# VectorE's order of four early steps, and 152 dummy matmuls in TensorE's early waits

## The diff under test

In VectorE's order S1.3.0 moves from behind QK.1.1 to directly behind S1.2.0, and QK.1.1 moves behind MX.0.6. TensorE runs 128x128 bf16 matmuls of identb with itself into bank 3, which nothing reads, ahead of five of its steps and ahead of their waits: 52 before T1.0.0, 14 before QKV.0.1, 48 before BT.0.0, 14 before T1.1.0 and 24 before TK.0.0.

```diff
 VECTOR_ORDER = """
-    S1.1.0 QK.0.1 QK.0.0 BE.0.0 SK.0.0 S1.2.0 QK.1.0 QK.1.1 S1.3.0 MX.0.6 MX.0.9 MX.0.1 MX.0.4 MX.0.3 MX.0.7
+    S1.1.0 QK.0.1 QK.0.0 BE.0.0 SK.0.0 S1.2.0 S1.3.0 QK.1.0 MX.0.6 QK.1.1 MX.0.9 MX.0.1 MX.0.4 MX.0.3 MX.0.7
...
+IDLE_BANK = 3
+RUN_BEFORE = {("T1", 0, 0): 52, ("QKV", 0, 1): 14, ("BT", 0, 0): 48, ("T1", 1, 0): 14, ("TK", 0, 0): 24}
...
+            def keep_running(times):
+
+                for _ in range(times):
+                    mm(one(IDLE_BANK)[:, 0:P], identb[:], identb[:], start=True, stop=True)
+
...
             pe.wait_ge(eyes_made, 1)
             for kind, b, n, place in TENSOR:
+                keep_running(RUN_BEFORE.get((kind, b, n), 0))
                 for unit in sorted(BEFORE.get((kind, b, n), ())):
                     wait_taken(unit)
```

## The computation

```python
x = x + attn(layernorm(x))
x = x + ffn(layernorm(x))

# attn: c = 128, h = 16, three elements a head in q3 and k3, eight in v
q3 = (x @ wq).reshape(b, t, h, 3).transpose(0, 2, 1, 3)
k3 = (x @ wk).reshape(b, t, h, 3).transpose(0, 2, 1, 3)
v = (x @ wv).reshape(b, t, h, hd).transpose(0, 2, 1, 3)
dot_scores = einsum('bhtd,bhsd->bhts', q3, k3) * scale
geo_bias = q_on_dir[..., :, None] * k_on_dir[..., None, :]
attn = softmax(where(causal, dot_scores + geo_bias, -inf))
out = (attn @ v).transpose(0, 2, 1, 3).reshape(b, t, c) @ wo

# ffn: shared expert + the two best of eight experts, hidden 512
probs = softmax(xf @ Wr)
topk_p, topk_i = top_k(probs, 2)
routed = sum of gate[e] * (gelu(xf @ Wfc[e] + bfc[e]) @ Wproj[e] + bproj[e])
```

## The kernel as it stood

| | |
|---|---|
| time, median of 3 runs | 597.27 us (596.37 to 597.45) |
| profiled execution | 598.93 us, its span 597.1 us |
| mean granted TensorE clock | 0.994 |
| busy: TensorE, VectorE, ScalarE, GpSimd | 550.8, 433.7, 389.9, 333.9 us |

### One profiled run, no edit

One profiled execution on the slowest core, in us unless ns is written; L12 is line 12 of the kernel. 1 busy time (PEld: TensorE's weight loads), 2 busy tenths in 40 slices (PEclk: granted clock), 3 DMA queues, 4 the chain that ended last, 5 costly groups with the idle time before them and its releaser, 6 DMA issues.

```text
span 597.1 us, 15942 instructions
## 1 busy us (share of the span) xinstructions
PE 550.8 (92%) x5318; PEld 420.3 (70%) x5318; DVE 433.7 (73%) x1147; ACT 389.9 (65%) x687; POOL 333.9 (56%) x434
## 2 busy tenths in 40 slices
PE   3788999999999999999899999999999999899987
PEld 2555556676565656666568887968877769789987
DVE  6699887899989987799984762534744435747888
ACT  5346677676746678847568768857695974554432
POOL 7844746659648777698856010350434377575353
PEclk9799999999999999999999999999999999999999
DMA  6232855000240640711055787877769767898893
GB/s 179 52 101 89 258 182 182 10 19 25 67 132 10 194 98 13 161 22 47 31 181 189 227 267 236 274 236 238 225 199 288 238 188 261 260 318 269 274 318 107
DMA packets 62430, 99.49 MB, mean 167 GB/s; under 512 B 9020, under 2 KB 47840, under 8 KB 61920
## 3 DMA queue, kind: packets, MB, share of 16 engines
q1 hardware_dynamic: 58512, 90.62, 49.4%
q0 software_dynamic: 3840, 7.87, 4.1%
HBM read 83.37 MB, written 31.80 MB: 193 GB/s over the span
## 4 chain that ended last, share of the span: by engine, by line
PE 58%; DVE 13%; issue 7%; DMA 7%; ACT 6%; SPq 5%; POOL 3%; DVEq 0%; POOLq 0%; ACTq 0%
PE banks L1433 10%; PE banks L1520 8%; PE banks L1392 7%; PE banks L1512 7%; PE banks L1343 7%; DVE negmax L1072 5%; DMA xblk<-xs 4%; PE banks L1490 4%; PE banks L1495 3%; ACT probs L930 3%; PE banks L1394 3%; PE banks L1414 2%; PE banks L1362 2%; PE banks L1406 1%; SPq L626 1%
## 5 line engine op out<-in xcount | busy, mean ns | idle before, releaser
L1072 DVE TENSOR_REDUCE negmax<-banks 128x2 f32<-128x768 f32 (+3 forms) x192 | 193.1, 1038 | 36.0 <-PE banks L1394 35.5
L930 ACT ACTIVATE probs<-banks 128x1024 f32<-128x1024 f32 x160 | 154.7, 1025 | 27.7 <-PE banks L1414 20.5
L796 POOL TENSOR_SCALAR_AFFINE_SELECT probs<-probs 128x512 f32<-128x512 f32 x128 | 82.0, 641 | 144.5 <-ACT probs L930 138.5
L968 ACT ACTIVATE hblk<-banks,wcur 128x128 f32<-128x128 f32 x340 | 95.1, 382 | 64.6 <-PE banks L1512 61.2
L1392 PE MATMUL banks<-kpad,qst 128*128 128x256 bf16 (+3 forms) x512 | 114.5, 300 | 6.2 <-DVE negmax L1072 2.7
L1394 PE MATMUL banks<-future,identb 128*128 128x128 bf16 x512 | 95.2, 219 | 0.0
L1512 PE MATMUL banks<-xblkT,wcur 128*128 128x128 f32 x680 | 90.0, 278 | 5.2 <-issue 2.4
L1520 PE MATMUL banks<-wcur,hblk 128*128 128x128 f32 x680 | 90.1, 278 | 0.7 <-ACT hblk L968 0.7
L1512 PEld LDWEIGHTS banks<-xblkT,wcur 128*128 128x128 f32 x680 | 81.9, 192 | 11.2 <-issue 5.6
L1520 PEld LDWEIGHTS banks<-wcur,hblk 128*128 128x128 f32 x680 | 82.1, 192 | 4.4 <-issue 3.5
L822 POOL DMA_INDIRECT xs<-x2n,row x64 | 64.1, 1002 | 36.6 <-issue 28.7
(11 more groups left out here) (156 smaller groups left out, 824.3 us busy)
## 6 DMA issues: line engine op xcount, KB each, us to landing
wcur<-wtab SPq DMA_DIRECT2D x85, 578.0 KB, 5.3
xs<-in_L_attn_x SPq DMA_DIRECT2D x8, 1188.0 KB, 8.2
xblk<-xs SPq DMA_DIRECT2D x85, 64.0 KB
ys<-yblk SPq DMA_DIRECT2D x34, 128.0 KB, 4.6
kpad<-kst SPq DMA_DIRECT2D x64, 64.0 KB, 2.1
xs<-in_L_attn_x SPq DMA_DIRECT2D x8, 505.0 KB, 4.6
acc<-in_L_attn_x SPq DMA_DIRECT2D x8, 256.0 KB, 5.5
wtab<-in_L_ffn_Wproj SPq DMA_DIRECT2D x4, 512.0 KB
```

What stands on the lines that cost most here:

```text
L796: pool.affine_select(out=v, in_=v, compare_op=ALU.is_ge, fill=0.0, base=0, pattern=[[0, R], [1, P]], channel_multiplier=-1).then_inc(maske ...
L930: nc.scalar.activation(probs[:, g % 2, heads[0]:heads[-1] + 1, at:at + P * sum(EUNITS[unit])], src, ACT.Exp).then_inc(exp_done, 1)
L968: ins = nc.scalar.activation(hblk[:, k % 3, q, :], one(PLACE["HB", g, s])[:, P * q:P * q + P], ACT.Gelu_apprx_tanh, bias=wcur[:, k % NW, 2 ...
L1072: dve.tensor_reduce(negmax[:, g, 0, tiles - 1, heads[0]:heads[-1] + 1], unit_view(PLACE["M", b, n], tiles), AX.X, ALU.max, negate=True).th ...
```

## Forecast, written ahead of the run

It took VectorE, busy without a gap from about 27 us, as the bound, so work left behind it there counts. A 0.25 us gain against a 0.8 us stall was summed to about +0.4 us: 597.7 us, range 595.6 to 599.5.

## Measured

The kernel now needs 0.51% more time.

The changed kernel takes 599.82 us (median of 10 runs, 597.02 to 603.16) against 597.14 us for the kernel before (10 runs, 595.95 to 598.81) on the same chip: a ratio of 1.0051, with a 95% interval of 1.0032 to 1.0069. It is slower by 2.7 us. The profiled execution of after took 603.16 us, its span 601.3 us, at a mean granted clock of 0.990; it is the slowest of the ten, so its span must not be read as the kernel's time.

The account below looks back on a forecast made before the run.

Parts of the forecast that it names:

- the late key rows: GpSimd: batch 1's key rows need the second split, so start at 27.9 us instead of 26.01, ending near 31.2.
- batch 3's mean can't fill VectorE's idle time: VectorE's idle 3.07 us mostly stays: the mean waits for batch 2's rows in the shared buffer, until near 23.0 us.
- the stall of 0.8 us near 32: VectorE: batch 1's late key transposes precede the sixth maximum's scores in TensorE's order, stalling it some 0.8 us.
- the dummies would fit into waits: TensorE, idle until 7.78 us: dummies holding full clock end the first transposes and projections about 1.4 us sooner.
- +0.4 us or so: Sum of the gain at the second maximum and the later VectorE stall, passed on to the kernel's end.
- a gain of 0.25 us: VectorE: the second maximum starts at 27.8 us instead of 28.05.
- The clock's risk: TensorE waits for the first split's bank until about 25 us; a clock fall there costs up to 1 us more.
- The forecast's way to a slower end: The fallen TensorE clock together with the late key rows: some 2 us, 599.3 us; slower had chance 0.28.

Follow-up runs that it names:

- the second trace of the changed kernel: The whole change run once more, nothing altered, beside the kernel before: 599.84 us against 597.13, ratio 1.0052.
- the second trace of the kernel before: The kernel before run against itself, nothing changed: 596.52 us against 596.53, ratio 0.9992.
- a shift of 24 instructions: The kernel before with 48 more waits at the start of TensorE's stream, no dummies, old order: 597.02 us against 596.53, ratio 1.0004.

## Afterwards

### Why the prediction was wrong

**The main cause.** The loss comes from VectorE's order, above all from batch 3's mean standing ahead of batch 1's splits. It waits for GpSimd's rows of batch 2, since there is one buffer of statistics. So VectorE idles 5.83 us, for the last 2.4 of them with the first half of batch 1's projections ready, and both splits queue behind the mean: the first one starts at 24.31 us, and at 20.71 us when the same dummies run in the old order. The mark used below is the end of the first 14 maxima, where the next step starts. With the 152 dummies in both kernels, the new order moves it from 38.39 to 41.33 us, 2.94 us, and the time from 597.29 us (ratio to the kernel before 1.0004, 0.9985 to 1.0023) to 599.84 us (1.0052, 1.0027 to 1.0077), 2.55 us. Over the single runs of the two the means differ by 2.1 us, with a 95% interval of 0.8 to 3.5 by resampling. TensorE's program is the same in both, so neither the dummies nor their instructions can make this difference. With 128 dummies in both kernels the mark goes from 38.81 to 41.35 us and the time from 596.44 to 598.50 us. Of the 2.94 us, 2.09 stay when batch 1's second split is put back ahead of the first maximum, and that kernel takes 599.26 us, so the place of batch 3's mean alone costs 2.0 us (1.9 by the means, 0.5 to 3.3). The other 0.85 us at the mark are the late key rows; in time they can't be told from noise.

**What held.** That batch 3's mean can't fill VectorE's idle time was right, and its dates too: forecast 23.0 to 24.2 us, measured 22.78 to 24.07; the first maximum's end 26.5 against 26.76, the second one's start 27.8 against 27.89. Batch 1's key rows at 27.9 came at 28.09, and the stall of 0.8 us near 32 came as waits of 0.67 and 0.17 us. That the dummies would fit into waits and hold nothing up was right as well, though their effect was undersized: batch 0's projections ended 2.1 us sooner and not 1.4 (10.88 against 12.98 us), and batch 2's rows 1.04 us sooner and not 0.6 to 0.9.

**The step that failed** is the sum: "+0.4 us or so, passed on to the end: 597.7 us, no measurable change". Its terms were a gain of 0.25 us, as the second maximum starts sooner, and a stall of 0.8 us, as the key rows come late. They add up to 0.55 us and not 0.4, and two things in them were wrong.

The smaller one is the size of the stall. Against the first trace of before the second maximum does start 0.22 us sooner (27.89 against 28.11 us), but from there to the mark it takes 13.33 us where it took 12.31, 1.02 us more: the two waits, and at each of them the overlap of neighbouring maxima that a break takes away. That leaves a lag of 0.80 us at the mark (0.92 in the second trace of the changed kernel).

The larger one is what the gain was counted from: one execution whose TensorE clock was at 0.50 from 17 to 23 us. The forecast set the new order, tied to GpSimd's rows at 22.7 us, against a first maximum at 27.00 us. In another execution of the kernel before it starts at 25.85 us and the second at 26.96, so the new order's second maximum is there 0.93 us later and not 0.25 sooner. Against that trace the two of the whole change are 1.95 and 2.06 us late at the mark. The old order profits wherever TensorE is fast early, the new one can't. The comparison that shows the cost whole is the one with the dummies in both kernels, and the forecast never asked what the dummies would be worth in the old order.

**The clock's risk was placed well, its size not.** The forecast gave up to 1 us for a fall of the clock in the gap before about 25 us. The clock did fall there in one trace of the whole change (0.54 from 23 to 26 us) and not in the other (1.00), and the mark differs by only 0.11 us, the wrong way round. A fall at 48 us, where VectorE waits for TensorE, cost 0.86 us in one execution and was absent in the next. The forecast's way to a slower end, the fallen clock together with the late key rows, gave 599.3 us, half a microsecond from the measured 599.8. That closeness is luck: the execution whose clock stayed at 1.00 reached the mark as late as the other. The range ended at 599.5 us, 0.3 us short of the median.

**What stays open.** The marks don't account for the whole loss against the kernel before. The changed kernel is 0.8 to 2.1 us late at the mark, by the traces compared, and 2.7 us late in time (1.9 to 4.1 by the interval). Nor is the gain of the dummies seen in time: alone they reach the mark 2.03 us before one trace of the kernel before and 0.88 us before another, and the time is level (1.0004, so between 0.9 us faster and 1.4 us slower). Chance within these intervals is enough to explain both, but that wasn't shown. One trace says where a part of the gain can go: the execution with the 152 dummies alone lost 1.1 of its 2.0 us between 42 and 100 us, beginning with a clock of 0.50 from 44 to 46 us, and was 1.2 us ahead at 310 us, where the second trace of the kernel before was 1.5 us ahead without any dummy. The one with 24 dummies lost 0.2 us there. That the dummies move the places at which TensorE's instructions are fetched was tried only by a shift of 24 instructions, which cost nothing (1.0004), while 152 dummies shift them by some 300; so this rival stands untested for what the dummies gain or lose, though not for the order's cost. Where the end differs, traces put the difference at the heads of expert blocks behind 300 us, where it varies by several us between executions of one program: the lag of the whole change at the end is +4.2 us in one trace and -1.3 us in the other, against the first trace of the kernel before, and the second trace of that kernel ends 3.9 us sooner than its first.

### What to carry to other kernels

Before a step is moved into an idle time, look up everything it waits for: an in-order engine that takes it too early idles with ready work behind it. Ask also which of two orders profits when an earlier wait gets shorter: a change that ends a slow stretch and a reordering that locks the engine to another one work against each other, and only kernels with and without each of them show it. Judge effects of 2 or 3 us by medians of many runs and by the lag at an early mark, since the span of one traced execution varied by 5.5 us here, and take a second trace of the kernel before, too. And look into the trace of an experiment whether its edit did what it was meant to: 48 waits in the source were 24 instructions in the trace.

### What the runs showed of the hardware

The granted clock doesn't tell all: in the second trace of the kernel before it reads 1.00 from 17 to 21 us, yet eight transposes take 1.01 us, and 0.61 us a little later; from their start to that of the next eight it is 0.81 us, and 0.45 us later, so TensorE ran there at about half speed. Durations of a known instruction are the safer reading. The moment at which speed comes back moved between executions of the same program, from 21.05 us to behind 22.8 us, with nothing in the program differing. So did what came before: four transposes at 14.8 us took 0.63 us in the first trace and 1.08 us in the second. The Trainium skill ("TensorE: Matmul & The Clock Gate", section "Part 1: The HAM clock gate") says that there are two levels, 1.2 and 2.4 GHz, and that the gate isn't tied to the start of the kernel; the two durations, 1.01 and 0.61 us, and the moved moment agree.

The eight key transposes at about 17.9 us took 1.01 us in all four traces without dummies and 0.61 us in all seven with them. Only 24 dummies, in the two waits before the slow stretch, brought the front as far forward as 152 (marks 38.37 and 38.39 us), each in one trace.
